# Routing weights from eight chosen exponentials, with row scaling on ACT and stores on SP

## What was changed

The eight largest scores give the mask at once, in the step's first part on DVE; the chosen exponentials are summed as they are masked, and one reciprocal scales them. ACT scales the rows (with a shift that DVE makes) and the diagonal. SP issues the three stores, and its loads are ordered ahead by steps. Cut to its core:

```diff
-        ROUTE = 8
+        ROUTE = 3
 # SP, per step
+                if valid(-2):
+                    adj_load(i.back(-2))
+                if valid(-1):
+                    x_load(i.back(-1))          # now waits x_read (was xf_done) and sums_done
+                if valid(3):
+                    t = i.back(3)
+                    sp.wait_ge(ranks_copied, t.n + 1)
+                    sp.dma_start(ranks_d[...], ranks_sb[:, t.slot(4), :]).then_inc(ranks_out[t.slot(4)], 16)
+                    sp.wait_ge(row_ready, t.n + 1)
+                    sp.wait_ge(xf_done, t.n + 1)
+                    sp.dma_start(rows_d[...], row[t.slot(4)][:, :]).then_inc(row_out[t.slot(4)], 16)
+                if valid(4):
+                    t = i.back(4)
+                    sp.wait_ge(base_done, t.n + 1)
+                    sp.dma_start(out[...], base[:, t.slot(2), :]).then_inc(base_out[t.slot(2)], 16)
 # ACT, per step
-                    act.wait_ge(max_done, t.n + 1)
+                    act.wait_ge(max_link, 2 * (t.n + 1))
+                    act.wait_ge(struck_done, t.n + 1)
                     if t.at_least(1):
-                        act.wait_ge(route_link, ROUTE * t.n)
+                        act.wait_ge(row_ready, t.n)
                     act.activation(e_sb[:, :], ps_scores, ACT.Exp, bias=neg_max[:, :], scale=1.0,
                                    accum_out=e_sum[:, :]).then_inc(exp_done, 1)
...
                     act.activation(ranks_sb[:, t.slot(4), :], ps_ranks, ACT.Copy).then_inc(ranks_copied, 1)
-                    act.wait_ge(ranks_copied, t.n + 1)
-                    act.dma_start(ranks_d[...], ranks_sb[:, t.slot(4), :]).then_inc(ranks_out[t.slot(4)], 16)
-                    act.wait_ge(route_link, ROUTE * (t.n + 1))
-                    act.dma_start(rows_d[...], row[t.slot(4)][:, :]).then_inc(row_out[t.slot(4)], 16)
-                if valid(4):
-                    t = i.back(4)
-                    act.wait_ge(base_done, t.n + 1)
-                    act.dma_start(out[...], base[:, t.slot(2), :]).then_inc(base_out[t.slot(2)], 16)
+                if valid(2):
+                    t = i.back(2)
+                    act.wait_ge(shift_done, t.n + 1)
+                    if t.at_least(4):
+                        act.wait_ge(row_out[t.slot(4)], 16 * t.round(4))
+                    act.activation(row[t.slot(4)][:, 0:D], x1[:, t.slot(4), :], ACT.Identity,
+                                   scale=rstd[:, :], bias=shift[:, :]).then_inc(xf_done, 1)
+                if valid(0):
+                    act.wait_ge(inv_done, i.n + 1)
+                    if i.at_least(1):
+                        act.wait_ge(sums_done, i.n)
+                    act.activation(mean_diag[:, :], ident[:, :], ACT.Copy, scale=inv_cnt[:, :]).then_inc(diag_done, 1)
                 if valid(-1):
                     zero_near(i.back(-1))
 # DVE: find_more
-                dve.tensor_scalar(mean_diag[:, :], ident[:, :], inv_cnt[:, :], None, ALU.mult).then_inc(nbr_ready, 1)
+                dve.wait_ge(idx_ready, i.n + 1)
+                dve.nop().then_inc(nbr_ready, 1)
 # DVE: row_max, after the max of the scores
+                dve.match_replace(struck[:, :], mx8[:, :], ps_scores, STRUCK).then_inc(struck_done, 1)
+                dve.wait_ge(struck_done, t.n + 1)
+                dve.tensor_scalar(mask[:, t.slot(4), :], struck[:, :], 0.99 * STRUCK, None, ALU.is_lt).then_inc(mask_done, 1)
 # DVE: graph_layer_and_route, routing part (tr)
-                    dve.wait_ge(exp_done, tr.n + 1)
-                    r.did(dve.reciprocal(inv_sum[:, :], e_sum[:, :]))
-                    r.did(dve.tensor_scalar(probs[:, :], e_sb[:, :], inv_sum[:, :], None, ALU.mult))
-                    r.did(dve.max(top8[:, :], probs[:, :]))
-                    r.did(dve.match_replace(struck[:, :], top8[:, :], probs[:, :], -1.0))
-                    r.did(dve.tensor_reduce(top_sum[:, :], top8[:, :], AX_X, ALU.add))
-                    dve.tensor_scalar(mask[:, tr.slot(4), :], struck[:, :], 0.0, None, ALU.is_lt).then_inc(mask_done, 1)
-                    r.did(dve.tensor_scalar(top_sum_eps[:, :], top_sum[:, :], 1e-8, None, ALU.add))
+                    dve.tensor_tensor(mask_sum[...], mask_sum[...], mask[...], ALU.add)     # now beside x1's first add
+                    dve.wait_ge(exp_done, tr.n + 1)                                        # now after x1's second add
+                    r.did(dve.scalar_tensor_tensor(out=e_top[:, :], in0=e_sb[:, :], scalar=1.0, in1=mask[...],
+                                                   op0=ALU.mult, op1=ALU.mult, accum_out=top_sum[:, :]))
+                    r.did(dve.scalar_tensor_tensor(out=top_sum_eps[:, :], in0=e_sum[:, :], scalar=1e-8,
+                                                   in1=top_sum[:, :], op0=ALU.mult, op1=ALU.add))
                     r.did(dve.reciprocal(inv_top[:, :], top_sum_eps[:, :]))
-                    r.did(dve.scalar_tensor_tensor(out=row[...][:, D:ROW], in0=probs[:, :], scalar=inv_top[:, :],
-                                                   in1=mask[...], op0=ALU.mult, op1=ALU.mult))
+                    dve.tensor_scalar(row[...][:, D:ROW], e_top[:, :], inv_top[:, :], None, ALU.mult).then_inc(row_ready, 1)
 # DVE: end of the step
-            def normalize(t):
-                dve.wait_ge(root_link, ROOT * (t.n + 1))
-                dve.tensor_scalar(row[s4][:, 0:D], x1[:, s4, :], mv[:, 0:1], rstd[:, :],
-                                  ALU.subtract, ALU.mult).then_inc(xf_done, 1)
+            def row_shift(t):
+                dve.wait_ge(root_link, ROOT * (t.n + 1))
+                dve.scalar_tensor_tensor(out=shift[:, :], in0=mv[:, 0:1], scalar=-1.0, in1=rstd[:, :],
+                                         op0=ALU.mult, op1=ALU.mult).then_inc(shift_done, 1)
 # PE, before the neighbour sums
                     pe.wait_ge(nbr_ready, t.n + 1)
+                    pe.wait_ge(diag_done, t.n + 1)
```

More of the change, by code:

```diff
@@ L99, in graph_moe_kernel @@
     NEWTON = 3
+    STRUCK = -3e38
     assert DC == 2 and IC == 4 and CQ == 4 and C <= 2048
@@ L177, in graph_moe_kernel @@
         rstd = tsb("rstd", [P, 1])
+        shift = tsb("shift", [P, 1])
         root_sb = tsb("root_sb", [P, 2])
@@ L184, in graph_moe_kernel @@
         e_sum = tsb("e_sum", [P, 1])
-        inv_sum = tsb("inv_sum", [P, 1])
-        probs = tsb("probs", [P, E])
-        top8 = tsb("top8", [P, 8])
+        e_top = tsb("e_top", [P, E])
         struck = tsb("struck", [P, E])
@@ L286, in graph_moe_kernel @@
         max_link = sem("max_link")
-        max_done = sem("max_done")
+        struck_done = sem("struck_done")
+        row_ready = sem("row_ready")
+        x_read = sem("x_read")
+        shift_done = sem("shift_done")
+        diag_done = sem("diag_done")
+        inv_done = sem("inv_done")
         exp_done = sem("exp_done")
@@ L394, in _, with x_load, step @@
             adj_load(Tile(0, 1))
[L396 to L400, removed]
+            def x_load(i):
                 if i.at_least(4):
-                    sp.wait_ge(xf_done, i.n - 3)
+                    sp.wait_ge(x_read, i.n - 3)
                     sp.wait_ge(sums_done, i.n - 3)
+                    apart(sp)
                 sp.dma_start(x_sb[:, i.slot(4), :], x[bass.ds(i.n * P, P), :]).then_inc(x_in[i.slot(4)], 16)
                 sp.dma_start(xn_sb[:, i.slot(4), :], xn_d[bass.ds(i.n * P, P), :]).then_inc(xn_in[i.slot(4)], 16)
+            x_load(Tile(0, 0))
+            def step(i, valid):
+                if valid(-2):
[5 more added lines that the diff above has]
+                    sp.wait_ge(ranks_copied, t.n + 1)
+                    apart(sp)
+                    sp.dma_start(ranks_d[:, bass.ds(t.n, 1), :].rearrange("e a p -> e (a p)"),
+                                 ranks_sb[:, t.slot(4), :]).then_inc(ranks_out[t.slot(4)], 16)
+                    sp.wait_ge(row_ready, t.n + 1)
+                    sp.wait_ge(xf_done, t.n + 1)
+                    apart(sp)
+                    sp.dma_start(rows_d[bass.ds(t.n * P, P), :], row[t.slot(4)][:, :])\
+                      .then_inc(row_out[t.slot(4)], 16)
+                if valid(4):
+                    t = i.back(4)
+                    sp.wait_ge(base_done, t.n + 1)
+                    apart(sp)
+                    sp.dma_start(out[bass.ds(t.n * P, P), :], base[:, t.slot(2), :])\
+                      .then_inc(base_out[t.slot(2)], 16)
             run_steps(sp, STEPS, NT, LAG, step)
@@ L624, in step @@
                     act.activation(ranks_sb[:, t.slot(4), :], ps_ranks, ACT.Copy).then_inc(ranks_copied, 1)
-                    act.wait_ge(ranks_copied, t.n + 1)
-                    act.dma_start(ranks_d[:, bass.ds(t.n, 1), :].rearrange("e a p -> e (a p)"),
-                                  ranks_sb[:, t.slot(4), :]).then_inc(ranks_out[t.slot(4)], 16)
-                    act.wait_ge(route_link, ROUTE * (t.n + 1))
```

(83 more changed lines are left out.)

## The computation

```python
def layer(x, adj, ...):                       # x 8192x256 float32, adj 8192x8192 int32
    xn = layernorm(x)
    # graph layer: mean of at most the first 64 neighbours of each row
    keep = (adj > 0) & (cumsum(adj > 0, axis=1) <= 64)
    cnt = keep.sum(axis=1, keepdims=True)
    nb_mean = (keep @ xn) / maximum(cnt, 1)
    x = x + leaky_relu(xn @ W_line.T + b_line) + where(cnt > 0, leaky_relu(nb_mean @ W_nb.T + b_nb), 0)
    # mixture of experts: 64 experts, 8 per row, 512 slots each, and a shared expert
    xf = layernorm(x)
    probs = softmax(xf @ gate_w.T + adaptive_bias)
    topw, topi = top_k(probs, 8)
    topw = topw / (topw.sum(axis=-1, keepdims=True) + 1e-8)
    y = experts(xf, topi, topw)               # silu(xf w1) * (xf w3) @ w2, rows past slot 512 dropped
    shared = silu(xf @ ws1) * (xf @ ws3) @ ws2
    return x + y + shared
```

## The kernel as it stood

| what | value |
|---|---|
| time before, median of 3 runs | 2630.38 us (2625.58 to 2630.57) |
| the profiled execution: own time, span | 2631.45 us, 2629.7 us |
| first and last sign of the token stage start at | 94.49 us, 1347.88 us |
| DVE, ACT, PE busy in 800 to 840 us | 35.47, 26.45, 33.34 of 40 us |
| the granted PE clock in 800 to 840 us | 0.93 |
| DVE's index search (L815), mean | 8.692 us |
| DVE's diagonal (L871), mean; ACT's xf_t copy (L644), mean | 0.304 us; 0.367 us |
| the L1216 block of eight matmuls, two tiles in a row | 5.33 us, then 3.63 us |
| adjacency load per tile; DMA share, 800 to 840 us | 4096 KB; 0.72 |

### Profiler output for the unedited kernel

One profiled execution on the slowest core, in us unless ns is written; L12 is line 12 of the kernel. 1 busy time (PEld: TensorE's weight loads), 2 busy tenths in 40 slices (PEclk: granted clock), 3 DMA queues, 4 the chain that ended last, 5 costly groups with the idle time before them and its releaser, 6 DMA issues.

```text
span 2629.7 us, 40356 instructions
## 1 busy us (share of the span) xinstructions
PE 2172.3 (83%) x11969; PEld 1713.5 (65%) x11969; DVE 1946.7 (74%) x4442; ACT 1458.4 (55%) x1859; POOL 1263.5 (48%) x1065
## 2 busy tenths in 40 slices
PE   0388848888488758887886899999999999999997
PEld 0255525555355435555553788888888888888886
DVE  6588878888788879888883676676676666666763
ACT  6466635666365536565651555555555555555553
POOL 0344434343334334444341366566666565565664
PEclk9899979999799979999997999999999999999999
DMA  8867636767376547676632566666666666666663
GB/s 349 343 264 283 256 149 239 280 256 271 128 288 247 224 164 291 244 290 247 258 137 69 156 151 164 154 150 165 154 152 156 156 156 155 154 158 155 150 163 38
DMA packets 209640, 523.58 MB, mean 199 GB/s; under 512 B 50851, under 2 KB 152674, under 8 KB 199127
## 3 DMA queue, kind: packets, MB, share of 16 engines
q1 hardware_dynamic: 110854, 408.14, 41.4%
q0 software_dynamic: 74880, 92.55, 19.0%
q10 hardware_dynamic: 23632, 19.95, 2.3%
HBM read 510.74 MB, written 63.06 MB: 218 GB/s over the span
## 4 chain that ended last, share of the span: by engine, by line
PE 73%; issue 10%; ACT 5%; DVE 4%; DMA 4%; ACTq 3%; POOL 1%; DVEq 0%; POOLq 0%; SPq 0%
PE bank L1248 14%; PE bank L1250 13%; PE bank L1249 13%; PE bank L1216 10%; PE bank L1153 8%; PE bank L1165 4%; PE bank L1162 2%; PE bank L1283 2%; PE bank L1204 1%; PE bank L1182 1%; ACT sums_t L607 1%; DMA near<-xn_d,idx 1%; ACTq L626 1%; ACTq L630 1%; DVE idx_more L837 1%
## 5 line engine op out<-in xcount | busy, mean ns | idle before, releaser
L479 POOL DMA_INDIRECT near<-xn_d,idx x512 | 513.4, 1003 | 780.9 <-DVE idx L815 573.3
L815 DVE FIND_INDEX8 idx<-ones,sign_sb 128x8 uint32<-128x8200 bf16 x64 | 556.3, 8692 | 0.0
L530 POOL DMA_INDIRECT gathered<-rows_d,slot_ids x256 | 288.3, 1126 | 414.9 <-DVE slot_ids L1052 312.1
L550 POOL DMA_INDIRECT out<-y_sb,add_ids x256 | 434.3, 1697 | 105.7 <-issue 84.6
L582 ACT ACTIVATE sign_sb<-adj_sb,minus_half 128x8192 bf16<-128x8192 int32 x64 | 455.2, 7112 | 22.7 <-DMA adj_sb<-in_adj 22.7
L1248 PE MATMUL bank<-slots_high,w_high 128*128 128x512 f32 x1024 | 405.9, 396 | 6.0 <-issue 2.8
L1250 PE MATMUL bank<-slots_high,w_low 128*128 128x512 f32 x1024 | 399.9, 391 | 0.0
L1249 PE MATMUL bank<-slots_low,w_high 128*128 128x512 f32 x1024 | 399.3, 390 | 0.0
L663 ACT ACTIVATE silu<-bank 128x512 f32<-128x512 f32 x256 | 151.9, 593 | 444.0 <-PE bank L1250 444.0
L1071 DVE TENSOR_TENSOR eh_sb<-silu,bank 128x512 f32<-128x512 f32 x256 | 175.1, 685 | 250.6 <-ACT silu L663 250.6
L1065 DVE TENSOR_TENSOR w_low<-w_sb,w_high 128x1024 fp32r<-128x1024 f32 x192 | 234.3, 1221 | 90.0 <-ACT w_high L683 89.3
(11 more groups left out here) (141 smaller groups left out, 3654.1 us busy)
## 6 DMA issues: line engine op xcount, KB each, us to landing
adj_sb<-in_adj SPq DMA_DIRECT2D x64, 4096.0 KB
w_sb<-in_w SPq DMA_DIRECT2D x192, 512.0 KB, 4.1
rows_d<-row ACTq DMA_DIRECT2D x64, 160.0 KB
sign_sb<-in_x SPq DMA_DIRECT2D x8, 1024.0 KB, 8.1
xn_d<-adj_sb SPq DMA_DIRECT2D x8, 1024.0 KB, 8.0
x_sb<-in_x SPq DMA_DIRECT2D x64, 128.0 KB, 2.2
xn_sb<-xn_d SPq DMA_DIRECT2D x64, 128.0 KB, 2.5
near<-xn_d,idx POOLq DMA_INDIRECT x512, 2.7
```

Source lines behind the costliest of these rows:

```text
L479: pool.indirect_dma_start(out=out_ap, out_offset=None, in_=xn_d, in_offset=bass.IndirectOffsetOnAxis(idx_ap, 0), bounds_check=T - 1, oob_i ...
L530: pool.indirect_dma_start(out=gathered[s][:, q, :], out_offset=None, in_=rows_d, in_offset=bass.IndirectOffsetOnAxis(slot_ids[t.slot(4)][: ...
L550: pool.indirect_dma_start(out=out, out_offset=bass.IndirectOffsetOnAxis(add_ids[t.slot(4)][:, q:q + 1], 0), in_=y_sb[t.slot(2)][:, q, :], ...
L815: dve.max_index(idx[s][:, :], ones8[:, :], sign_sb[:, s, :]).then_inc(idx_ready, 1)
```

## On the chip

Change in run time: -2.6%.

The changed kernel takes 2563.27 us (median of 4 runs, 2556.40 to 2566.47) against 2630.48 us in the runs beside it. The ratio is 0.9744, 95% interval 0.9721 to 0.9768. That is 67 us less; 2562 were predicted. The profiled execution took 2563.52 us, its span is 2561.8 us.

A forecast was written before the change was run, and what follows sets the result against it. Two loops, ACT with PE and DVE alone, were taken to bound the 64-tile token stage. Between savings of 0.8 and 1.6 us per tile it took a little over 1.1, 68 us in all: 2562 us, range 2522 to 2602.

The forecast's parts named there:

- a little over 1.1: Token stage: the forecast saving in us per tile, 68 us in total.
- The stores hold ACT for 1.8 us: ACT after the ranks copy: three store issues take 1.8 us; row scaling and diagonal replace them at 0.75, gaining 1.0.
- short step: Token stage: the shorter of two alternating step times, 17.9 us before, forecast 16.9 in the loop through ACT and PE.
- its own loop: DVE's work per token-stage tile: loses scaling 0.43, diagonal 0.30, routing 0.35 us, and then takes about 17.2 us.
- Long steps: Token-stage steps of 19.7 us, with matmuls at the lower PE clock; forecast 18.7 us, and perhaps rarer.
- If the long steps vanish: Token stage: the step is then 17.2 us, saving 1.6 per tile, about 100 us.
- two loops: Token stage: one loop through ACT and PE, forecast 16.9 or 18.7 us; the other DVE itself, about 17.2 us.
- The way to slower: SP's adjacency load, behind three stores, lands 2 us after ACT wants to sign: about 2690 us; slower had chance 0.05.
- its two cases: Token stage: long steps as frequent as before, some 50 us saved; or none at all, about 100 us saved.

## Looking back

### Why the prediction was right in its total, and which step of it missed

The main cause: the token stage is held by two things that have to give together, ACT's stretch between the h_t copy and the next sign, and DVE's step with its search. The change shortens both. ACT's stretch fell from 4.67 to 3.49 us (medians), DVE's own step, where it waits least, from 17.9 to 17.1 us, and the mean step (leaving out those with extra search rounds) from 18.96 to 17.83 us: 1.13 less, where "a little over 1.1" was forecast. Neither half paid by itself. With the stores alone moved the kernel took 2621.42 us (ratio 0.9987, 0.9959 to 1.0015); with everything but the stores, where ACT carries the scaling and the diagonal on top of the stores, 2718.50 us, slower than before (1.0339); with both 2563.27 us (0.9744). On top of the stores the new routing alone gives 2607.49 us, the row scaling and the diagonal on ACT alone 2582.48 us. So of the 67 us hardly any come with the stores by themselves, and about 58 (2621.42 - 2563.27) with DVE's relief, once the stores are off ACT; about two thirds of these or more, 39 to 44 us, belong to the scaling and the diagonal. (The kernel before itself differed by 4 us between the groups of runs that these figures come from.)

- *The stores hold ACT for 1.8 us, and scaling and diagonal take 0.75 in their place; short step 16.9 us.* Right. They take 0.79 us, and the short step is 16.77 us. The single instructions were under-sized (scaling 0.59, not 0.38 us; diagonal 0.39, not 0.3), but each starts before the one ahead of it has ended. The Trainium skill, in "Trainium Kernel Development and Optimization", section "Key Constraints", says that DMAs issued from the SP, ACT and POOL queues run on the same 16 DMA engines, and that issuing from several engines saves only the issue time. The trace agrees: what ACT saved is the 1.8 us in which it issued, and a gather issued beside a load still took 9.1 us.
- *DVE loses about 1.1 us of work, its own loop takes 17.2 us.* The loop is 17.1 us, but the relief was over-sized: DVE's busy time fell from 1946.7 to 1899.8 us, 0.73 us per tile. The sum left out the shift that DVE makes instead (0.16 us), and the routing gave about 0.16 us, an estimate from these figures (0.73 - 0.43 - 0.30 + 0.16), not the 0.35 taken for it.
- *Long steps, with the shared expert's matmuls at the lower PE clock, may get rarer, since PE's wait for xf_t gets shorter.* Right: steps with such a block fell from 26 to 4 of 53. That the clock falls with this wait was shown: with PE given other matmuls during it, the kernel before had 2 such blocks instead of 26.
- *If the long steps vanish, the step is 17.2 us and about 100 us are saved.* This is the step that failed. The low-clock steps did nearly vanish, and the mean stayed at 17.83 us. The prediction had two loops that run side by side and took the longer of them; the runs showed them tied by a third path, DVE's search, POOL's eight gathers, and PE's sums two steps on. ACT and PE, at 16.77 us, draw ahead of DVE at 17.1, until PE comes for a last gather that has not landed. Steps in which PE waited for a late gather rose from 3 to 15 of 53. The kernel before with the low clock filled away did the same: 21 late steps, and a mean step of 18.57 us, only 0.39 less. (Its total, 2629.27 us, ratio 1.0009, shows nothing of that: its 59 steps took 17.0 us less, and its expert stage 14.3 us more, for a reason that was not found.)
- *The way to slower, adjacency loads too late for the sign.* It did not come: ACT waited for them only at the start (21.7 us in total, 22.7 before). The load's place matters in another way: where it starts as the last gather is issued, that gather takes 9.1 us to land. With the stores alone moved, issuing the load early took PE's wait for gathers from 64.1 to 1.1 us and the time from 2621.42 to 2606.13 us.

The total came out at 2563 because the forecast lay between its two cases, long steps as frequent as before and none at all; the time landed between them for another reason, the gathers. The size was right, one of the steps that gave it was not, and that the two agree to about a microsecond is luck.

What stays open: in every kernel that was run but the one with ACT issuing the stores on top of its new work, the mean step lies 0.7 to 1.1 us above DVE's own step. Late gathers make up part of it (29 us over the 53 ordinary steps of the changed kernel); the rest, steps of 20 us and more in which several waits follow each other, was not isolated.

### What to carry to other kernels

Where two engines' loops are nearly as long, relieving one shows almost nothing and loading the other can cost more than it gives, so the parts of such a change can't be priced one by one: price what is left on each engine, together. A step that gets shorter also eats the slack of every transfer that was in time until now; look for the ones that land late and are needed last. Read the effect of a change in the stage where it acts as well as in the total: matmuls put into PE's wait left the total where it was, while the token stage got 17.0 us shorter and the expert stage 14.3 us longer.

### What the runs showed of the hardware

- A gather issued beside the start of a 4096 KB load took 9.1 us to land in both kernels, against a median of 2.6 us. In the kernel before, 13 last gathers of a tile with the load issued within 0.65 us of them took 8.5 to 10.2 us; with ACT issuing the stores in the changed kernel, one whose load was issued 6.1 us later stood in a stretch with a median of 2.1 us. With the load running beside all eight, the median was 7.3 us.
- In the kernel before, PE waited 108.4 us for xf_t over 58 steps, 1.9 us each, and 26 of 53 shared-expert blocks behind that wait ran at the lower clock; with seven 128x128 matmuls put into it, 2 of 53 did. With everything changed but the stores, where PE also waited for the scaled rows (51 times; 3 times in the kernel before), 52 of 53 did, and a block took 5.37 us on average, where 3.70 is that at full clock.
- A per-partition scale of 128x256 from SBUF took 0.59 us on ACT and 0.43 on DVE, and 128x128 0.39 and 0.30; ACT's copy of 128x256 from PSUM took 0.37 us.
